# Who issues what in the opening of a three-layer attention kernel: the first pair's maximum rows, the first loads and the mask rows

## The chip, the cores and the metric

One Trainium2 chip, all 8 cores. Each core computes one element of the batch and shares nothing with the others. The metric is the device time of the slowest core, in microseconds (us), as the median of several runs.

## The reference, cut to what matters

```
x = x + tanh(g_xattn[0]) * xattn(layernorm(x), ctx, mask, L0 weights)     # layer 0, masked, over ctx
x = x + tanh(g_ffn[0])   * block(layernorm(x))                            # layer 1 (self-attention), then a
                                                                          # mixture of 8 experts ("swiglu")
x = x + tanh(g_xattn[1]) * xattn(layernorm(x), ctx, L1 weights)           # layer 2, over ctx
x = x + tanh(g_ffn[1])   * lora_experts(layernorm(x))                     # "lora"
# xattn and block's attention: 16 heads of 16; softmax(q k^T / 4) v, then Wo
# scores = where(mask, scores, -1e8) in layer 0
```

Per core x and ctx are 512 x 256, float32.

## The kernel before, in words

A matmul's float32 operands are split into a high part (rounded to fp32r) and a low part (the rest), and three products of parts stand in for one. ScalarE usually writes a high part, VectorE or GpSimd the low one by a subtraction.

**An attention layer** (`attention(layer)`, one function for each engine) begins with tasks in the order of `shared_schedule`: C (ctx transposed, layer 0 alone), T (normalised x transposed), K, Q. Then come 45 steps. The 16 heads are 8 pairs; a pair has 4 steps, one for each 128 query rows, and a step scores both heads of the pair ("sides"). VectorE takes the negated row maximum of each (`TENSOR_REDUCE`, L1339). For the first `DIRECT[layer]` pairs (1, 2, 2) the scores are made straight from the parts (`score_alone`, L808, in layer 0 after a two-row product for the mask, L796). From then on they read `q_stack` and `k_stack` (`score`, L824), in which the parts of a head lie interleaved over partitions, so that one matmul does the three products. These stacks are filled by DMAs from `qk_part` (`start_stack`, L371): 6 for Q and 6 for K in each half c of the heads, 24 a layer.

Eight steps later (`LAG`) the same pair is scored again, transposed, with its maxima as two more rows of `q_stack` (`score_again`, L853); ScalarE takes the exponential (L1130) and TensorE weighs V with it (`weigh`, L896). The maxima come there thus: GpSimd splits them (`split_max`), TensorE transposes them (task N, L699, pair 0 in step 5), ScalarE writes `max_rows` (in the memory of `gates_t`, L1048), and two DMAs (L450) carry them into `q_stack`. `score_again` of a pair's first step waits for `max_loaded[pair]`.

**SyncE's queue** issues nearly all DMAs, in program order, and waits in place: at the start consts, mask, ctx, the K, Q and V weights, the rest of consts, three `wo`; then, when GpSimd has made `fill_rows` (five operations and two waits for its own results, L521 to L528), four DMAs of mask and one rows into the stacks (`set_rows`, L438); then the 24 stack DMAs of the layer (side 1 of layer 0's K, half 0, is ScalarE's); and behind them `load_max` for pairs 0 to 7. In layer 1 the order is the same. In layer 2 K's stack DMAs are issued before the layer begins, and Q's follow as Q comes.

V's four tasks in layer 0 are at steps 4 to 7, two bias tasks B at steps 6 and 7 (`V_AT`, `B_AT`). V, B and N share one PSUM bank (`X_BANK`), so that each waits until the one before it has been read.

`keep_clock(n)` (L859) issues n matmuls of the identity with no use but to keep TensorE active.

## Time and profile before

| | us |
|---|---|
| median of 3 runs | 457.43 |
| all three | 457.43, 454.09, 488.82 |
| the profiled execution's own time | 459.96 |
| span of its slowest core (core 3), which the profile shows | 458.2 |
| spans of its cores 0 to 7 | 451.5, 433.4, 445.4, 458.2, 438.1, 438.2, 447.4, 436.3 |

On core 3 TensorE is busy 432.2 us (94%), VectorE 289.1 (63%), ScalarE 203.7 (44%), GpSimd 129.9 (28%). A busy TensorE is not a TensorE at full clock: the profile's granted clock of a stretch is 1.00 at 2.4 GHz and 0.50 at 1.2 GHz. The eight cores run one program on data of one shape, so a difference between their spans is one of clock or of DMA.

### The profile page before, as it was taken

The page shows a single profiled execution, that of the slowest core. Times are in us where ns is not written, and L with a number is a line of the kernel's source. Part 1 is how long each engine was busy: PE and PEld are TensorE (multiplying, and loading weights), DVE is VectorE, ACT ScalarE, POOL GpSimd, SP SyncE. Part 2 cuts the span into 40 slices and gives each one's busy share as a digit, 9 for nine tenths or more (in the row PEclk, how much of TensorE's full clock was granted, in tenths as well). Part 3 has the DMA queues.
Part 4 walks back from the last instruction along what each step waited for, and adds up shares of the span by engine and source line. Part 5 has one row for each costly group of instructions (what it writes and reads, how often), then busy time and mean ns, then how long its engine had stood idle before and what let it go on. Part 6 is the DMA issues. An engine that isn't in the chain of part 4 may idle for free.

```text
span 458.2 us, 7282 instructions; the slowest of 8 cores (433.4 to 458.2 us)
## 1 busy us (share of the span) xinstructions
PE 432.2 (94%) x2744; PEld 284.4 (62%) x2744; DVE 289.1 (63%) x547; ACT 203.7 (44%) x381; POOL 129.9 (28%) x150
## 2 busy tenths in 40 slices
PE   5969999999979999999999999999999989999997
PEld 4645334348643333457788888888889754444876
DVE  5673568525755545525797777777776698882355
ACT  2311568852315545866552243233311408886342
POOL 4604314002101110033654554463431024200002
PEclk9975579999985555999999999999999999999999
DMA  8670100040641100018003033030024230000001
GB/s 218 164 197 5 48 25 4 3 142 3 160 118 47 26 1 2 3 65 347 1 3 121 18 139 137 0 139 2 8 85 118 60 105 4 3 2 2 1 1 46
DMA packets 11670, 29.47 MB, mean 64 GB/s; under 512 B 1748, under 2 KB 3924, under 8 KB 10612
## 3 DMA queue, kind: packets, MB, share of 16 engines
q1 hardware_dynamic: 9860, 24.95, 17.5%
q10 hardware_dynamic: 1776, 4.06, 3.0%
q8 instruction: 22, 0.36, 0.3%
q14 instruction: 12, 0.10, 0.1%
HBM read 18.52 MB, written 0.52 MB: 42 GB/s over the span
## 4 chain that ended last, share of the span: by engine, by line
PE 85%; DVE 5%; ACT 3%; DMA 2%; SPq 2%; issue 2%; POOL 0%; DVEq 0%; ACTq 0%
PE ps L916 19%; PE ps L896 14%; PE ps L933 10%; PE ps L853 9%; PE ps L824 8%; PE ps L859 5%; PE ps L676 4%; PE ps L688 2%; PE ps L808 2%; ACT probs L1130 2%; SPq L371 2%; PE ps L705 1%; PE ps L872 1%; DVE neg_max L1339 1%; PE ps L716 1%
## 5 line engine op out<-in xcount | busy, mean ns | idle before, releaser
L1339 DVE TENSOR_REDUCE neg_max<-ps 128x1 f32<-128x512 f32 x192 | 123.3, 686 | 56.6 <-PE ps L824 51.1
L1130 ACT ACTIVATE probs<-ps 128x512 f32<-128x512 f32 x192 | 103.9, 595 | 58.8 <-PE ps L853 58.8
L896 PE MATMUL ps<-probs,v_aug 128*32 128x256 f32 x768 | 71.0, 453 | 1.3 <-ACT probs L1130 1.3
L1164 ACT ACTIVATE o_t<-ps 128x512 f32<-128x512 f32 x32 | 19.1, 598 | 81.2 <-PE ps L916 81.2
L853 PE MATMUL ps<-stacks 50*128 50x512 f32 (+1 forms) x192 | 50.3, 524 | 3.7 <-ACT probs L1130 3.7
L824 PE MATMUL ps<-stacks 48*128 48x512 f32 (+1 forms) x152 | 46.0, 601 | 3.9 <-DMA stacks<-qk_part 3.3
L859 PE MATMUL ps<-consts 128*128 128x128 f32 x276 | 43.2, 299 | 6.6 <-DMA consts<-in_consts 3.6
L576 POOL CAST max_parts<-neg_max 128x8 fp32r<-128x8 f32 x24 | 4.6, 190 | 153.6 <-DVE neg_max L1339 153.6
L916 PE MATMUL ps<-x_part,stacks 128*128 128x512 f32 x192 | 46.6, 392 | 0.0
L916 PE MATMUL ps<-x_part,odd_space 128*128 128x512 f32 x192 | 46.5, 391 | 0.0
L859 PEld LDWEIGHTS ps<-consts 128*128 128x128 f32 x276 | 38.4, 208 | 11.4 <-DMA consts<-in_consts 3.6
L824 PEld LDWEIGHTS ps<-stacks 48*128 48x128 f32 (+1 forms) x152 | 17.5, 227 | 41.3 <-DVE neg_max L1339 29.8
L896 PEld LDWEIGHTS ps<-probs,v_aug 128*32 128x32 f32 x768 | 16.9, 116 | 37.3 <-issue 20.3
L916 PEld LDWEIGHTS ps<-x_part,stacks 128*128 128x128 f32 x192 | 35.1, 188 | 7.2 <-ACT x_part L1034 0.2
L916 PEld LDWEIGHTS ps<-x_part,odd_space 128*128 128x128 f32 x192 | 35.1, 188 | 6.7
L853 PEld LDWEIGHTS ps<-stacks 50*128 50x128 f32 (+1 forms) x192 | 21.6, 221 | 17.2 <-ACT probs L1130 9.3
L933 PEld LDWEIGHTS ps<-stacks,qk_part 128*128 128x128 f32 x192 | 25.0, 191 | 1.6 <-POOL qk_part L617 0.4
L933 PE MATMUL ps<-stacks,qk_part 128*128 128x256 f32 x192 | 25.6, 283 | 0.0
L933 PE MATMUL ps<-odd_space,odd_hid 128*128 128x256 f32 x128 | 25.1, 282 | 0.0
L933 PEld LDWEIGHTS ps<-odd_space,odd_hid 128*128 128x128 f32 x128 | 20.8, 191 | 0.5
L808 PE MATMUL ps<-qk_part,odd_space 64*128 64x512 f32 x120 | 19.3, 426 | 1.2 <-DVE neg_max L1339 0.8
L1270 DVE RECIPROCAL rec<-ps 128x16 f32<-128x16 f32 x12 | 3.1, 258 | 26.6 <-PE ps L705 26.6
(174 smaller groups left out, 593.6 us busy)
## 6 DMA issues: line engine op xcount, KB each, us to landing
stacks<-qk_part SPq DMA_DIRECT2D x69, 128.0 KB, 2.9
probs<-in_exp_w SPq DMA_DIRECT2D x5, 1536.0 KB, 6.9
raw<-in_exp_w SPq DMA_DIRECT2D x2, 1536.0 KB, 7.5
w_raw<-in_att_w ACTq DMA_DIRECT2D x6, 256.0 KB, 2.7
raw<-in_exp_w ACTq DMA_DIRECT2D x1, 1536.0 KB, 8.0
raw<-in_lora_w SPq DMA_DIRECT2D x2, 512.0 KB, 3.9
w_raw<-in_att_w SPq DMA_DIRECT2D x3, 256.0 KB, 8.4
wo<-in_att_w SPq DMA_DIRECT2D x3, 256.0 KB, 9.1
```

Source lines behind the costliest of these rows:

```text
L371: eng.dma_start(dst[row:row + SHARED_ROW - 2:3, CP * c:CP * c + CP, :].bitcast(F32), qk_part[HALF * side:HALF * side + HALF, op, part, c, ...
L676: last = pe.matmul(out, w_part[wp][:, m, c, tile(i)], data[ap][:, c, :], start=(n, c) == (0, 0), stop=(n, c) == (K_PIECES - 1, NC - 1))
L808: last = pe.matmul(banks[side], q_alone[at, pair, qp, t * P:t * P + P], qk_part[at, 1, kp, 0, :], start=n == 0 and not MASKED_LAYER[layer] ...
L824: pe.matmul(ps[:, M_BANK[SIDES * i + side], :], q_stack[at, pair, t * P:t * P + P], k_stack[at, pair, :], start=True, stop=True).then_inc( ...
L853: pe.matmul(ps[:, E_BANK[SIDES * i + side], :], k_stack[at, pair, kt * P:kt * P + P], q_stack[at, pair, :], start=True, stop=True).then_in ...
L859: pe.matmul(ps[:, bank, 0:P], ident, ident, start=True, stop=True)
L896: last = pe.matmul(ps[at:at + VW, PV_BANK, cols], v_aug[:, kt, SIDES * pair + side, :], probs[:, (NT * pair + kt) % PROBS, side, QH * half ...
L916: last = pe.matmul(dst[:, f % 2, :], part(e, wp, which)[:, c * FF + f * P:c * FF + f * P + P], x_part[ap][:, c, :], start=k == 0, stop=k == 5)
L933: last = pe.matmul(ps_y[:, t % 2, 0:D], hid_part[e % 2][ap][:, f, t * P:t * P + P], part(e, wp, 2)[:, f * D:f * D + D], start=k == 0, stop ...
L1130: act.activation(probs[:, slot, side, :], ps[:, E_BANK[SIDES * e + side], :], ACT.Exp, scale=SCALE).then_inc(exped, 1)
L1164: act.activation(silu[:, f % 2, :], ps_g[:, f % 2, :], ACT.Silu).then_inc(silu_made, 1)
L1339: dve.tensor_reduce(neg_max[:, pair % 2, side, t:t + 1], ps[:, M_BANK[SIDES * i + side], :], AX.X, ALU.max, negate=True).then_inc(maxed, 1)
```

## The change

- Pair 0's two maximum-row DMAs, in each layer, are issued by ScalarE right after its copy N (`start_max`), and not by SyncE; SyncE keeps pairs 1 to 7.
- ScalarE's queue loads x and then the K and Q weights. SyncE, after consts, mask and ctx, waits until ctx has landed, and then loads V's weights, the rest of consts and `wo`.
- The mask rows come of one `tensor_scalar` on VectorE, ahead of its norm, with two levels from a table for each row; GpSimd's five operations are gone. GpSimd fills `v_aug` in their place, ahead of its wait for the normalised x.
- ScalarE takes C before it splits the K and Q weights, and splits V's after T. The high-part products of K and Q wait for the high part of the weight alone; the low part is waited for by the next pass.
- Of the stack DMAs in layer 0, ScalarE issues Q's high part, half 0 (4 DMAs), after its copy of Q for the direct scores, and no longer the three of K ahead of Q.
- Layer 0's V tasks are at steps 3 to 6. `keep_clock` counts: at the start 7, 4, 1 for 9, 3, 2; one more at each layer's step 8; one more at steps 5, 6 and 7 of layer 2.

The hunks that only repeat the above in other words (the call in `score_alone` that waits for `fill_made` 1 and not 5, and the constants' names) are cut:

```diff
@@ -60,7 +61,7 @@
-V_AT = {0: (4, 5, 6, 7), 1: (3, 4, 6, 7)}
+V_AT = {0: (3, 4, 5, 6), 1: (3, 4, 6, 7)}
 B_AT = (6, 7)
@@ -91,9 +92,9 @@
 WARM_CLOSING = 2
-WARM_AT_FIRST = {"C": 9, "T": 3, "K": 2}
+WARM_AT_FIRST = {"C": 7, "T": 4, "K": 1}
 NO_WEIGHING = [LAG] + [LAG + 8 * g + 1 for g in range(1, NG)]
-WARM_STEPS = ({}, {1: 1, 2: 1, 5: 1}, {i: 1 for i in range(LAG)})
+WARM_STEPS = ({}, {1: 1, 2: 1, 5: 1}, {i: 1 + (i > 4) for i in range(LAG)})
 WARM_PARTS = 4
@@ -344,18 +345,11 @@
+    STACKED_BY_ACT = (0, 0, 0, 0)
     STACK_DMAS = SIDES * (len(Q_ORDER) + len(K_ORDER))
-    STACKED_BY_ACT = [(0, 1)]
-
-    def stack_sides(layer, op, c, by_act):
-
-        if c == 0 and (layer, op) in STACKED_BY_ACT:
-            return (1,) if by_act else (0,)
-        return () if by_act else (0, 1)
-
-    def start_stack(eng, layer, op, c, part, by_act):
+    def start_stack(eng, layer, op, c, part):
@@ -365,13 +359,19 @@
         for r in range(len(order)):
-            for side in stack_sides(layer, op, c, by_act):
+            for side in range(SIDES):
                 if order[r] == part:
+    def start_max(eng, layer, i):
+        for side in range(SIDES):
+            row = HALF * side + max_row(layer)
+            eng.dma_start(q_stack[row:row + 2, i, :].rearrange("r (t q) -> r t q", t=NT).bitcast(F32),
+                          max_rows[2 * NT * side:2 * NT * side + 2 * NT, :].bitcast(F32)).then_inc(max_loaded[i], 16)
+
     def start_weights(eng, layer, kind):
@@ -428,7 +428,8 @@
             for part in range(2):
-                start_stack(sp, layer, op, c, part, False)
+                if (layer, op, c, part) != STACKED_BY_ACT:
+                    start_stack(sp, layer, op, c, part)
@@ -440,15 +441,11 @@
         def load_max(layer, i):
-
             if i in N_BY_DVE:
                 sp.wait_ge(x_act, x_act_of((layer, "N", i)))
-            for side in range(SIDES):
-                row = HALF * side + max_row(layer)
-                sp.dma_start(q_stack[row:row + 2, i, :].rearrange("r (t q) -> r t q", t=NT).bitcast(F32),
-                             max_rows[2 * NT * side:2 * NT * side + 2 * NT, :].bitcast(F32)).then_inc(max_loaded[i], 16)
+            start_max(sp, layer, i)
@@ -461,17 +458,17 @@
         sp.dma_start(c_in[:, :, :], tiles_of(ins["ctx"])).then_inc(ctx_loaded, 16)
-        for kind in KINDS_W:
-            start_weights(sp, 0, kind)
-        sp.dma_start(consts[:, CONST_FIRST:], ins["consts"][:, CONST_FIRST:]).then_inc(rest_loaded, 16)
-        for n in range(LAYERS):
-            sp.dma_start(wo[:, n], ins["att_w"][n, 3]).then_inc(wo_loaded, 16)
-                sp.wait_ge(fill_made, 5)
+                sp.wait_ge(ctx_loaded, 16)
+                start_weights(sp, 0, "V")
+                sp.dma_start(consts[:, CONST_FIRST:], ins["consts"][:, CONST_FIRST:]).then_inc(rest_loaded, 16)
+                for n in range(LAYERS):
+                    sp.dma_start(wo[:, n], ins["att_w"][n, 3]).then_inc(wo_loaded, 16)
+                sp.wait_ge(fill_made, 1)
                 set_rows(k_stack, SHARED_ROW, slice(FILL_AT, FILL_AT + 4))
@@ -490,7 +487,7 @@
                     load_stack(2, 0, c)
-            for i in range(PAIRS):
+            for i in range(1, PAIRS):
                 load_max(layer, i)
@@ -514,26 +511,14 @@
         pool.memset(one_rows[:, :].bitcast(F32), 1.0).then_inc(ones_made, 1)
-        rows = slice(0, FILL_AT + 4)
-        pick = const("fill_pick", rows)
-        pool.wait_ge(mask_loaded, 16)
-        pool.wait_ge(const_loaded, 16)
-        pool.tensor_scalar(fill_f[rows, :], mask_b[rows, :], -MASKED, MASKED, ALU.mult, ALU.add).then_inc(fill_made, 1)
-        pool.wait_ge(fill_made, 1)
-        pool.tensor_copy(fill_rows[rows, :], fill_f[rows, :]).then_inc(fill_made, 1)
-        pool.wait_ge(fill_made, 2)
-        pool.tensor_scalar(fill_f[rows, :], fill_f[rows, :], pick[:, 0:1], pick[:, 2:3], ALU.mult, ALU.add).then_inc(fill_made, 1)
-        pool.tensor_scalar(fill_rows[rows, :], fill_rows[rows, :].bitcast(F32), pick[:, 1:2], None, ALU.mult).then_inc(fill_made, 1)
-        pool.wait_ge(fill_made, 4)
-        pool.tensor_tensor(fill_rows[rows, :], fill_rows[rows, :].bitcast(F32), fill_f[rows, :], ALU.add).then_inc(fill_made, 1)
+        pool.memset(v_aug[:, :, :, :], 0.0).then_inc(v_set, 1)
+        pool.wait_ge(v_set, 1)
+        pool.memset(v_aug[:, :, :, HD:HD + 1], 1.0).then_inc(v_set, 1)
+        pool.wait_ge(v_set, 2)
         pool.wait_ge(normed, NT)
             low_weight(m)
-        pool.memset(v_aug[:, :, :, :], 0.0).then_inc(v_set, 1)
-        pool.wait_ge(v_set, 1)
-        pool.memset(v_aug[:, :, :, HD:HD + 1], 1.0).then_inc(v_set, 1)
-        pool.wait_ge(v_set, 2)
         for n, weights in enumerate(gate_weights):
@@ -669,6 +654,8 @@
                         pe.wait_ge(x_act, x_act_of(source))
+                        pe.wait_ge(w_high, 3 * stage + m + 1)
+                    if i == 0 and (wp, ap) == (1, 0):
                         pe.wait_ge(w_low, 3 * stage + m + 1)
@@ -846,7 +833,7 @@
             if i + LAG in NO_WEIGHING:
-                keep_clock(2, E_BANK[SIDES * i])
+                keep_clock(3 if i == 0 else 2, E_BANK[SIDES * i])
             rows = max_row(layer) + 2
@@ -1091,33 +1078,35 @@
                 act.dma_start(x_res[:, :, :], tiles_of(ins["x"])).then_inc(x_loaded, 16)
+                for kind in KINDS_W[:2]:
+                    start_weights(act, 0, kind)
                 act.wait_ge(const_loaded, 16)
                 act.activation(gates4[:, :], const("g"), ACT.Tanh).then_inc(gate_made, 1)
-                for m, kind in enumerate(KINDS_W):
+                for c in range(NC):
+                    take(0, "C", c)
+                for m, kind in enumerate(KINDS_W[:2]):
                     act.wait_ge(w_loaded[kind], 16)
                     act.activation(w_part[0][:, m], w_raw[:, m], ACT.Copy).then_inc(w_high, 1)
-                    if m == 0:
-                        for c in range(NC):
-                            take(0, "C", c)
-            low_of = None
             for kind, i, _ in before[layer]:
                 take(layer, kind, i)
+                if (layer, kind, i) == (0, "T", 1):
+                    act.wait_ge(w_loaded["V"], 16)
+                    act.activation(w_part[0][:, 2], w_raw[:, 2], ACT.Copy).then_inc(w_high, 1)
                 if kind == "Q" and i < DIRECT[layer]:
                     take_alone(layer, i)
-                if low_of is not None:
-                    start_stack(act, layer, low_of, 0, 1, True)
-                    low_of = None
+                if (layer, kind, i) == (0, "Q", 0):
+                    start_stack(act, *STACKED_BY_ACT)
                 if (layer, kind, i) == (2, "Q", 1):
                     act.activation(exp_early[:, :], pair_pick[:, 0:1], ACT.Exp)
-                if i == 0 and kind in "QK" and (layer, "QK".index(kind)) in STACKED_BY_ACT:
-                    low_of = "QK".index(kind)
-                    start_stack(act, layer, low_of, 0, 0, True)
             for i in range(STEPS):
                     take(layer, "N", N_AT.index(i))
+                    if i == N_AT[0]:
+                        act.wait_ge(x_act, x_act_of((layer, "N", 0)))
+                        start_max(act, layer, 0)
                 if i in O_COPY_AT[:NG - 1]:
@@ -1318,6 +1307,12 @@
             if layer == 0:
+                rows = slice(0, FILL_AT + 4)
+                levels = const("fill_levels", rows)
+                dve.wait_ge(const_loaded, 16)
+                dve.wait_ge(mask_loaded, 16)
+                dve.tensor_scalar(fill_rows[rows, :], mask_b[rows, :], levels[:, 0:1], levels[:, 1:2],
+                                  ALU.mult, ALU.add).then_inc(fill_made, 1)
                 norm(0, x_res, lambda t: dve.wait_ge(x_loaded, 16))
@@ -1504,12 +1499,12 @@
     put("fold", np.tile(np.eye(E0, dtype=np.float32), (P // E0, 1)))
-    pick = np.zeros((P, 3), np.float32)
-    pick[:, 1] = 1.0
+    levels = np.zeros((P, 2), np.float32)
     for at in (0, FILL_AT):
-        pick[at + 1] = (1.0, -1.0, 0.0)
-    pick[FILL_AT + 2:FILL_AT + 4] = (0.0, 0.0, 1.0)
-    put("fill_pick", pick)
+        levels[at] = (-MASKED_HIGH, MASKED_HIGH)
+        levels[at + 1] = (MASKED_HIGH - MASKED, MASKED - MASKED_HIGH)
+    levels[FILL_AT + 2:FILL_AT + 4] = (0.0, 1.0)
+    put("fill_levels", levels)
     put("pair_pick", (np.arange(P)[:, None] % CP == np.arange(max(DIRECT))).astype(np.float32))
```

## Rows read from the trace of the kernel before

**Rows 1.** The view of cores: span, mean granted clock

```profile
core 3: 458.2 us, clock 0.911
...
core 7: 436.3 us, clock 0.980
```

**Rows 2.** Timeline, TensorE, core 3: start, duration, then the instruction

```profile
111.10 1.48 PE L662 MATMUL ps<-consts,x_norm 128*128 128x128 f32 x8
...
212.56 1.46 PE L662 MATMUL ps<-consts,x_norm 128*128 128x128 f32 x8 [0.75 <-ACT v_aug L1043]
...
357.87 1.64 PE L662 MATMUL ps<-consts,x_norm 128*128 128x128 f32 x8 [0.21 <-DVE x_norm L1227]
```

**Rows 3.** The same, first two rows core 7, the last core 5

```profile
105.24 1.48 PE L662 MATMUL ps<-consts,x_norm 128*128 128x128 f32 x8
...
190.78 1.46 PE L662 MATMUL ps<-consts,x_norm 128*128 128x128 f32 x8 [0.75 <-ACT v_aug L1043]
...
98.28 1.47 PE L662 MATMUL ps<-consts,x_norm 128*128 128x128 f32 x8
```

**Rows 4.** The page's granted clock, core 3, 40 slices of 11.5 us

```profile
PEclk9975579999985555999999999999999999999999
```

**Rows 5.** Timeline, layer 1, core 3; in brackets the wait and who ended it

```profile
115.98 16.64 SPq L371 DMA_DIRECT2D stacks<-qk_part  x24
...
127.93 0.27 ACT L1048 ACTIVATE gates_t<-ps 16x128 fp32r<-16x128 f32 x1 [0.72 <-PE ps L699]
...
131.69 0.50 PE L824 MATMUL ps<-stacks 48*128 48x512 f32 x2
...
135.16 1.22 PE L859 MATMUL ps<-consts 128*128 128x128 f32 x4 [2.97 <-DMA stacks<-gates_t]
```

**Rows 6.** The chain that ended last, layer 1, core 3

```profile
133.37 1.75 DMA stacks<-gates_t
```

**Rows 7.** Windows: PE, PEld, DVE, ACT, POOL busy; clock, DMA share, GB/s; cores 3, 3, 7, 7, 3

```profile
128.00:132.00 4.00, 4.00 (x28) 2.74 (x26) 3.44 (x6) 0.82 (x3) 0.00 (x0) 1.00 0.60 170
...
136.00:182.00 46.00, 45.35 (x237) 16.29 (x236) 23.45 (x37) 22.79 (x45) 7.04 (x14) 0.50 0.07 19
...
130.00:134.00 4.00, 3.99 (x19) 1.57 (x19) 1.29 (x2) 2.31 (x5) 0.00 (x0) 0.50 0.22 67
...
136.00:185.00 49.00, 47.20 (x406) 21.83 (x402) 30.70 (x52) 37.28 (x73) 11.89 (x22) 1.00 0.10 33
...
376.00:430.00 54.00, 51.94 (x439) 24.09 (x439) 34.90 (x59) 38.53 (x76) 9.43 (x18) 1.00 0.01 2
```

**Rows 8.** Timeline, core 3: two steps of layer 1, two steps of layer 2

```profile
142.34 0.63 PE L853 MATMUL ps<-stacks 50*128 50x512 f32 x2
...
144.50 0.63 PE L853 MATMUL ps<-stacks 50*128 50x512 f32 x2
...
379.56 0.39 PE L853 MATMUL ps<-stacks 50*128 50x512 f32 x2
...
380.85 0.40 PE L853 MATMUL ps<-stacks 50*128 50x512 f32 x2
```

**Rows 9.** Timeline of the start, core 3: GpSimd's first mask operation, VectorE's norm

```profile
5.44 0.61 POOL L521 TENSOR_SCALAR fill_f<-mask_b 68x512 f32<-68x512 uint8 x1 [4.52 <-DMA mask_b<-in_mask]
...
9.10 0.16 DVE L128 SCALAR_TENSOR_TENSOR small<-small 128x4 f32<-128x4 f32 x1
...
9.29 1.22 DVE L130 SCALAR_TENSOR_TENSOR small<-small 128x4 f32<-128x4 f32 x1
```

**Rows 10.** Layer 0, core 3: timeline three times, then the chain

```profile
8.99 1.06 PE L657 MATMUL ps<-consts,h_res 128*128 128x128 f32 x8 [1.17 <-DMA h_res<-in_ctx]
...
10.52 6.19 SPq L438 DMA_DIRECT2D stacks<-fill_rows  x4
...
28.93 0.80 PE L824 MATMUL ps<-stacks 50*128 50x512 f32 x2 [3.34 <-DMA stacks<-qk_part]
...
29.72 1.58 PE ps L688 x6
```

More of the change, by code:

```diff
@@ L35 @@
 MASKED = -1e8 / SCALE
+MASKED_HIGH = -float(762 * 2 ** 19)
 RSQRT_SEED, RSQRT_GAIN, RSQRT_OFFSET = 0x5F1FFFF9, 0.703952253, 2.38924456
@@ L103 @@
 CONST_PARTS = [("ident", P), ("bq", 2 * NC), ("bk", 2 * NC), ("ln1", NC), ("ln2", NC), ("gate_w", NC * E0),
-               ("wg", NC * E1), ("g", 4), ("bg", 1), ("iota", 8), ("pair_pick", max(DIRECT)), ("fill_pick", 3), ("fold", E0),
+               ("wg", NC * E1), ("g", 4), ("bg", 1), ("iota", 8), ("pair_pick", max(DIRECT)), ("fill_levels", 2), ("fold", E0),
                ("bv", 2 * NC * P), ("bo", 2 * D)]
@@ L789, in score_alone @@
                 if layer == 0:
-                    pe.wait_ge(fill_made, 5)
+                    pe.wait_ge(fill_made, 1)
                     pe.wait_ge(ones_made, 1)
```

## The prediction

> **What bounds the kernel now.** I read the cores first: one program, one shape, and yet core 3 takes 458.2 us and core 7 436.3, with mean granted clocks of 0.911 and 0.980 [rows 1]. The metric is the slowest core, so the question is where core 3 loses 22 us. The normalised x is transposed once at the head of every stage, and those rows cut the span into stages [rows 2, 3]. Layer 0 lasts to 111.10 on core 3, 105.24 on core 7, 98.28 on core 5. Layer 1 takes 212.56 - 111.10 = 101.5 us on core 3 and 190.78 - 105.24 = 85.5 on core 7. What follows takes 458.2 - 212.56 = 245.6 and 436.3 - 190.78 = 245.5: nothing there tells the cores apart. All the difference lies in layers 0 and 1.
>
> The page's clock row says what it is: core 3 runs at half clock in slices 3 to 5 and again in 12 to 15, and nowhere else [rows 4]. Layer 1 shows the moment. SyncE issues the layer's 24 stack DMAs one after another, from 115.98 to 132.62, 0.69 us each; ScalarE has written pair 0's maximum rows at 127.93 + 0.27 = 128.20, but their two DMAs are behind the 24 in the queue. TensorE ends step 8's first scores at 132.19, waits 2.97 us, and goes on at 135.16, when the second of the two has landed [rows 5, 6]. Before that wait the granted clock is 1.00 (2.4 GHz); after it, from 136 to 182, it is 0.50 (1.2 GHz). Core 7 has the same wait, is at 0.50 from 130 to 134 and back at 1.00 from 136 on [rows 7]; the other six cores have the wait and the fall too, and come back after anything between. What a step costs is in the distance of its transposed scores: 144.50 - 142.34 = 2.16 us at half clock, 380.85 - 379.56 = 1.29 at full [rows 8]. Layer 2 is the control: the same loop, with pair 0's maximum DMAs behind no such backlog, and 1.00 throughout its steps from 376 on [rows 7]. So what bounds layer 1 is a queue of DMA issues, 3 us of it directly and up to 18 through the clock.
>
> **The change, part by part.**
>
> Maximum rows in layer 1. ScalarE can issue from 128.3. Two issues take it to 129.7 at the stack DMAs' 0.69 us each; with the 1.75 us that the landing took [rows 6] they are there at 131.4. TensorE wants them at 132.2, so there is 0.8 us to spare and the 2.97 us wait goes. What is late next: the stacks of half 0 were there in time for step 8's scores (no wait at 131.69 [rows 5]), and pair 1's maximum rows are wanted four steps later, at 137, with SyncE free from 132.6. ScalarE's queue behind the two issues holds V's copies and no exponential yet, so at most 1.4 us moves there, under TensorE's own work. If the wait goes, I take it that the clock stays, by layer 2's example. Then layer 1 takes, by core 7, 85.5 - 3.0 - 2.4 (some 6 us at half clock, by a loss of 0.87 in 2.16, or 0.40) = 80.1; by core 3, 101.5 - 3.0 - 0.40 x 47 = 79.7. I take 80.4, as a few things are never perfect: **-21.1 us on core 3**, 5 on core 7. Bounds: -21.8 if all of it goes, -3.0 if the clock falls anyway, 0 if the rows land no sooner.
>
> The start of layer 0. GpSimd's mask operations leave the time of VectorE's norm. There a tiny operation takes 0.16 us alone, but 1.22 beside one of GpSimd's [rows 9]: 1.06 us regained at that one, and I count as much again for all the others. The one mask operation comes ahead of the norm: it starts when the mask lands, at 5.44, and I price it by GpSimd's operation on the same rows, 0.61 [rows 9]; between 0.2 and 1.2 us on VectorE. Net -1.0 us for the normalised x, between -1.9 and +0.2. GpSimd's `v_aug` fill lies in the first microseconds, where it waits for DMAs anyway. No K stack issues ahead of Q on ScalarE bring Q another 1 to 2 us forward. Together the direct scores begin some 3 us sooner.
>
> But they don't set the end. The first scores from the stacks do: TensorE waits 3.34 us for them, until 28.93 [rows 10]. SyncE could begin with the stacks only at 10.52 + 6.19 = 16.71, when the mask rows' DMAs had been issued. Now five issues (V, rest, three `wo`) stand behind ctx, which had landed at 8.99 [rows 10], and ahead of those four: at up to the 0.69 us of a stack issue each, these start at 11 to 12.5, and SyncE reaches the stacks at 17 to 19. It then issues 8 of half 0 and not 9, and ScalarE 4, not 3. Each microsecond of delay in that queue is one at 28.93. I put the first stacked scores where they were, between -2.5 and +7 (the 7 is 1.5 MB of loads moved into the stack copies' time, at the 170 to 200 GB/s that such stretches reach [rows 7]). So the 3 us won in front become 3 us more of waiting, of which V's first task, now at step 3, fills its own length. That task is off the later path: 1.58 us at half clock [rows 10]. **-1.6 us**, bounds -6 and +7. In layer 0 the maximum rows were not waited for, and their move costs and gives nothing: ScalarE waits for TensorE there. The half-clock time of layer 0 I leave as it is.
>
> The warming matmuls. Two calls' worth cost 1.22 us at half clock [rows 5], so one costs 0.6 there and 0.3 at full: three extra at step 8 and three in layer 2's steps, the latter half covered by VectorE's maxima: **+1.2 us** (0.3 to 2.1). Those at the start lie under waits for DMAs.
>
> Sum on the profiled execution: 459.96 - 21.1 - 1.6 + 1.2 = 438.5. Core 3 stays the slowest, since layer 0 alone now tells the cores apart. The profiled execution is 2.5 us over the median of the runs shown (459.96 against 457.43), so 436.0.
>
> The Trainium skill, in DMA: Bandwidth & Descriptors, section Issuing engines are not separate DMA queues, speaks against the main gain: DMAs of all engines run on the same 16 DMA engines, and another issuer saves only the sequencer's time, "usually small relative to the DMA itself". By that page the sum would have 0 in place of -21.1.
>
> **The rivals.** *The rows land no sooner.* The two small DMAs of ScalarE could be served behind the stack copies in flight. Then TensorE still goes on at 135 and the clock falls: 459.96 - 1.6 + 1.2 - 2.5 = 457. Against it: the 16 engines' share is 0.60 there [rows 7], not full, and it was 16.6 us of issuing, 24 times 0.69, that the rows waited for, against 1.75 for landing [rows 5, 6]. It is what the skill's sentence would mean here, and the row says the sequencer is not small in this place.
>
> *The clock falls without the wait.* Something else in layer 1 (short gaps between steps) lets it fall on one core. Then -21.1 shrinks to between -3 and -14: 443 to 454, say 450. Against it: layer 2, and 1.00 up to the very wait. For it: eight draws, of which the slowest counts.
>
> *Layer 0 gets its clock too*, or the slowest core fares there as core 5 did, 98.28 in place of 111.10 [rows 3]: 436 - 12.8 = 423. For it: less idle time at the start. Against it: the wait for the stacks grows.
>
> *Slower.* SyncE's stack issues in layer 0 come 7 us late. It is one queue: ctx, five loads, four mask-row DMAs of 1.5 us each, stacks. It costs 7 us of waiting and another 4 by 10 us more at half clock. It decides only if layer 1's half-clock time stays as well, that is where the gain there is under 11 us: 459.96 + 11 - 3 + 1.2 - 2.5 = 467.
>
> **How the numbers follow.** A measurement of this kernel can tell about 2% from no change, 9.1 us: faster is below 448.3, slower above 466.6. The forecast (429 to 443) has 0.55; layer 0's clock repaired as well (420 to 429) 0.17; the clock falling anyway 0.16, half of it below 448; the rows no sooner 0.08; slower 0.04. Faster 0.80, same 0.16, slower 0.04. The range of 420 to 449 leaves out the upper half of the second rival, the first and the last: 0.2.
>
> **What would show it.** In the changed profile: no wait for a maximum DMA before layer 1's step 8 and two ScalarE issues at its copy N; layer 1 from transpose to transpose about 80 us on all cores, with the clock row all nines there; half clock in layer 0 alone. Tiny VectorE operations of 0.16 us in the first norm; the first stacked scores still at 27 to 31 us, behind a wait of 3 to 6. The stages after layer 1 within 1 us of 245.5. I am wrong if the clock row shows fives in layer 1 on any core without a wait ahead of them, or if the stacks of layer 0 come after 32.

## The result, and the profile after

The changed kernel takes 436.93 us (median of 4 runs, 436.61 to 447.67), the kernel before 458.14 in the runs beside it (4 runs, 454.09 to 488.82). The medians differ by 4.6%. Some executions of either kernel fall in a slower state, with a lower clock on some of the cores; without these the ratio is 0.956 with an interval of 0.948 to 0.965: 4.4% faster. The gain is not the same on every chip: runs 8 and 12 below, with the same kernel, have 3.9% and 1.5% by the medians. The forecast was 436.0, in a range of 420 to 449. The profiled execution took 436.61 us, 23.35 less than the one before; its slowest core is now core 2, with core 1 beside it. The view of cores (span, mean granted clock), against [rows 1]:

```profile
core 1: 434.8 us, clock 0.979
core 2: 434.8 us, clock 0.983
core 3: 433.6 us, clock 0.987
...
core 7: 431.7 us, clock 0.984
```

Core 3 gave up 24.6 us and core 7 only 4.6: of the 22 us between them 1.9 are left. The transposes that open each stage, core 2 (start, duration, instruction), against [rows 2, 3], and under them the page's row of the granted clock, against [rows 4]:

```profile
106.77 1.48 PE L647 MATMUL ps<-consts,x_norm 128*128 128x128 f32 x8
...
187.74 1.47 PE L647 MATMUL ps<-consts,x_norm 128*128 128x128 f32 x8 [0.75 <-ACT v_aug L1030]
```

```profile
PEclk9995999999999999999999999999999999999999
```

Layer 1 takes 187.74 - 106.77 = 81.0 us, on core 2 and on each of the other seven (80.95 to 81.02); before, it took 85.4 to 101.9. What follows takes 434.8 - 187.74 = 247.1, against 245.6. The fives of layer 1 have gone from all eight clock rows. What is left is in layer 0: each core has a stretch at 0.50 that begins between 30 and 34 us and ends between 40 and 48. Layer 1's moment on core 2, as a timeline, against [rows 5]:

```profile
111.65 16.51 SPq L365 DMA_DIRECT2D stacks<-qk_part  x24
...
123.61 0.27 ACT L1035 ACTIVATE gates_t<-ps 16x128 fp32r<-16x128 f32 x1 [0.72 <-PE ps L686]
...
123.91 1.30 ACTq L372 DMA_DIRECT2D stacks<-gates_t  x2
...
127.38 0.50 PE L811 MATMUL ps<-stacks 48*128 48x512 f32 x2
127.81 0.94 PE L846 MATMUL ps<-consts 128*128 128x128 f32 x6
```

SyncE still issues for 16.5 us, to 128.16. ScalarE's two issues leave at 123.91 and end at 125.21, and TensorE goes from the scores at 127.38 into its warm matmuls (those of `keep_clock`) at 127.81 and on, with no wait. The windows of core 2 (busy time of PE, PEld, DVE, ACT, POOL; then clock, DMA share, GB/s), against [rows 7]:

```profile
28.00:34.00 6.00, 0.80 (x6) 0.60 (x6) 3.53 (x6) 0.71 (x2) 0.40 (x2) 0.73 1.06 208
...
36.00:44.00 8.00, 7.17 (x24) 5.01 (x24) 3.07 (x5) 1.42 (x4) 0.00 (x0) 0.50 0.23 53
...
136.00:182.00 46.00, 44.16 (x379) 20.62 (x377) 27.55 (x48) 34.87 (x68) 10.26 (x19) 1.00 0.08 26
```

From 136 to 182 the clock is 1.00, and TensorE puts 379 matmuls through where core 3 put 237 at 0.50 [rows 7].

The front of layer 0 went otherwise than foreseen. First three more rows of the kernel before, from the timeline of core 3 around [rows 9], then the same core of the changed kernel, first its norm, then what answers to [rows 10]:

```profile
5.17 1.41 DVE L1203 BATCH_NORM_STATS2 stats<-x_res 128x6 f32<-128x256 f32 x4 [5.17 <-DMA x_res<-in_x]
...
7.03 0.59 DVE L1215 TENSOR_SCALAR small<-mean_var 128x4 f32<-128x4 f32 x1
...
10.75 1.38 DVE L1227 TENSOR_SCALAR x_norm<-x_res,mean_var,small 128x256 f32<-128x256 f32 x4
```

```profile
6.77 0.54 DVE L1314 TENSOR_SCALAR fill_rows<-mask_b,consts 68x512 fp32r<-68x512 uint8 x1 [6.77 <-DMA mask_b<-in_mask]
7.23 1.40 DVE L1192 BATCH_NORM_STATS2 stats<-x_res 128x6 f32<-128x256 f32 x4
...
9.08 0.17 DVE L1204 TENSOR_SCALAR small<-mean_var 128x4 f32<-128x4 f32 x1
...
10.47 0.17 DVE L131 SCALAR_TENSOR_TENSOR small<-small 128x4 f32<-128x4 f32 x1
...
10.87 1.38 DVE L1216 TENSOR_SCALAR x_norm<-x_res,mean_var,small 128x256 f32<-128x256 f32 x4
```

```profile
10.40 1.94 PE L642 MATMUL ps<-consts,h_res 128*128 128x128 f32 x8 [3.34 <-DMA h_res<-in_ctx]
...
12.55 6.23 SPq L439 DMA_DIRECT2D stacks<-fill_rows  x4
```

The tiny operations take 0.17 now, so from the first of them to `x_norm` it is 10.87 - 9.08 = 1.79 us, against 10.75 - 7.03 = 3.72 before. But the statistics start at 7.23 and not at 5.17 (when x had landed), since the mask operation ahead of them waits for the mask, and that landed at 6.77 and not at 5.44. The last step of the norm, which writes `x_norm`, starts at 10.87, against 10.75: nothing won. The context landed at 10.40, against 8.99; the mask rows are issued to 18.78, against 16.71. The first stacked scores start at 33.24 on core 3, against 28.93 [rows 10]; on core 2:

```profile
34.38 0.80 PE L811 MATMUL ps<-stacks 50*128 50x512 f32 x2 [5.58 <-DMA stacks<-qk_part]
```

Over the eight cores that start lies at 30.4 to 34.4 (median 33.2), before at 27.9 to 32.1 (30.1); the direct scores start at a median of 22.1, before 22.2. That delay of 3.1 us is itself uneven from one execution to the next: the same kernel has medians of 31.5 in both runs 8 and 12, and the front of the kernel before has 29.8 and 29.7 in runs 1 and 3. Layer 0 takes 102.7 to 107.1 us (mean 105.7), before 98.3 to 111.1 (mean 105.0).

### The profile page after: what moved, and what is told of

It is laid out like the page before. It is cut to its first block, busy times and chain, and to the rows that moved or that the text cites. A ratio compares the mean times of both kernels' runs of the same rounds, so it can differ in the third digit from the quotient of the medians.

```text
span 434.8 us, 7294 instructions; the slowest of 8 cores (430.6 to 434.8 us)
## 1 busy us (share of the span) xinstructions
PE 406.4 (93%) x2752; PEld 279.3 (64%) x2752; DVE 287.7 (66%) x548; ACT 204.0 (47%) x381; POOL 125.1 (29%) x145
## 4 chain that ended last, share of the span: by engine, by line
PE 84%; DMA 4%; DVE 4%; ACT 3%; issue 2%; SPq 2%; POOL 1%; DVEq 0%; ACTq 0%
PE ps L903 20%; PE ps L883 12%; PE ps L920 11%; PE ps L840 8%; PE ps L811 7%; PE ps L846 6%; PE ps L663 3%; PE ps L795 3%; PE ps L675 3%; ACT probs L1119 2%; DMA h_res<-in_ctx 2%; DMA stacks<-qk_part 2%; PE ps L647 2%; PE ps L692 2%; PE ps L859 1%
## 5 line engine op out<-in xcount | busy, mean ns | idle before, releaser
L883 PE MATMUL ps<-probs,v_aug 128*32 128x256 f32 x768 | 60.1, 390 | 1.3 <-ACT probs L1119 1.3
L840 PE MATMUL ps<-stacks 50*128 50x512 f32 (+1 forms) x192 | 43.3, 450 | 4.5 <-ACT probs L1119 4.5
L811 PE MATMUL ps<-stacks 48*128 48x512 f32 (+1 forms) x152 | 37.9, 495 | 6.1 <-DMA stacks<-qk_part 5.6
L811 PEld LDWEIGHTS ps<-stacks 48*128 48x128 f32 (+1 forms) x152 | 14.6, 187 | 34.4 <-DVE neg_max L1334 22.9
L883 PEld LDWEIGHTS ps<-probs,v_aug 128*32 128x32 f32 x768 | 15.7, 108 | 29.4 <-ACT probs L1119 20.7
L840 PEld LDWEIGHTS ps<-stacks 50*128 50x128 f32 (+1 forms) x192 | 18.2, 183 | 16.9 <-ACT probs L1119 9.3
L1401 DVE TENSOR_TENSOR o_raw<-o_t,ps 128x512 f32<-128x512 f32 x16 | 11.0, 687 | 14.0 <-PE ps L903 14.0
```

What stands on the lines that cost most here:

```text
L811: pe.matmul(ps[:, M_BANK[SIDES * i + side], :], q_stack[at, pair, t * P:t * P + P], k_stack[at, pair, :], start=True, stop=True).then_inc( ...
L840: pe.matmul(ps[:, E_BANK[SIDES * i + side], :], k_stack[at, pair, kt * P:kt * P + P], q_stack[at, pair, :], start=True, stop=True).then_in ...
L883: last = pe.matmul(ps[at:at + VW, PV_BANK, cols], v_aug[:, kt, SIDES * pair + side, :], probs[:, (NT * pair + kt) % PROBS, side, QH * half ...
```

## The experiments

Twelve runs were made (two of them, 8 and 12, of the changed kernel as it is), in three groups of four; a group shares a chip and the runs of the kernel before. "Stages" below are from transpose to transpose as above, and stage times are those of the one execution that was profiled. The first median is the run's, the one it is set against that of the kernel before in its group, if nothing else is said. Of the twelve medians only those of runs 8 and 10 fell where the main theory put them; most of the others came out higher, with a long stretch at a lower clock on some core, so the stage times and the clock carry the argument, and not the medians.

**1. The kernel before with pair 0's maximum rows alone on ScalarE.**

```diff
-            for i in range(PAIRS):
+            for i in range(1, PAIRS):
                 load_max(layer, i)
...
                     take(layer, "N", N_AT.index(i))
+                    if i == N_AT[0]:
+                        act.wait_ge(x_act, x_act_of((layer, "N", 0)))
+                        start_max(act, layer, 0)
```

> The kernel before, with one part of the change alone: pair 0's maximum rows are issued by ScalarE in every layer. Theory (the queue of 24 issues and the clock after its wait are the gain): layer 1 takes 80 to 82 us on every core, no half clock there, and the slowest core is set by layer 0 (98 to 111) plus 81 plus 245.5: 435 to 441 us in all, nearly the whole gain of the change. Rival (the rows land no sooner from another queue): the wait and the half clock stay, 455 to 459. Rival (the clock falls without the wait): layer 1 at 83 to 98 on some core, 443 to 455.

441.79 us against 455.35, 3.0% by the medians; the interval of the ratio, 0.954 to 0.989, does not clear the 2% that would make it faster beyond doubt. Layer 1 takes 80.65 to 80.70 us on all eight cores. The timeline of core 3 shows the two issues in the middle of SyncE's backlog, and the window of core 5, its slowest, shows the clock:

```profile
118.75 0.27 ACT L1051 ACTIVATE gates_t<-ps 16x128 fp32r<-16x128 f32 x1 [0.72 <-PE ps L702]
119.05 1.31 ACTq L378 DMA_DIRECT2D stacks<-gates_t  x2
```

```profile
128.00:185.00 57.00, 55.00 (x457) 25.39 (x456) 38.66 (x64) 40.95 (x81) 9.84 (x23) 1.00 0.16 39
```

The stages after layer 1 take 245.6 and layer 0 101.9 to 112.7 (mean 107.0), as before within its scatter. These two issues alone repair layer 1. On the same chip the whole change took 451.60 (run 12), more than this one edit.

**2. The changed kernel with those rows back on SyncE**, the reverse edit.

> The changed kernel, with pair 0's maximum rows given back to SyncE behind the 24 stack DMAs. Theory: the wait of some 3 us before layer 1's step 8 is back on all cores, the clock falls to half after it, layer 1 takes 85 to 102 us depending on the core, and the total is 452 to 460. Rival (the other parts brought the gain): under 442.

462.57 us (448.22 to 471.87), against 455.35 (452.06 to 463.13). Layer 1 is back at 87.7 to 94.4 us, and so is the wait: 2.4 to 3.5 us on six cores, 0.9 and 1.0 on cores 2 and 3. Core 0's timeline and window, and the wait of core 2:

```profile
128.38 1.28 PE L846 MATMUL ps<-consts 128*128 128x128 f32 x6 [3.28 <-DMA stacks<-gates_t]
```

```profile
135.21 1.09 PE L846 MATMUL ps<-consts 128*128 128x128 f32 x6 [0.87 <-DMA stacks<-gates_t]
```

```profile
120.00:160.00 40.00, 36.35 (x211) 15.15 (x207) 22.11 (x36) 17.64 (x37) 7.04 (x14) 0.66 0.16 50
```

All that the rest of the change does is in this kernel, and its median is not below that of the kernel before. Together with run 1 that shows one edit to be the cause of layer 1's gain. Cores 2 and 3 are another case: they show a clock of 0.81 from 20 us on (see run 12), no 0.50 in layer 1, and a layer 1 of 87.7 and 87.8.

**3. The kernel before, with the wait in layer 1 filled.** The rows come as late as ever; TensorE runs 26 more warm matmuls ahead of them (the number in the call counts pairs of matmuls in the trace, here and below).

```diff
+FILL_LAYER1 = 13
...
             pair, kt = i // NT, i % NT
+            if layer == 1 and i == 0:
+                keep_clock(FILL_LAYER1)
             if kt == 0:
                 pe.wait_ge(max_loaded[pair], 16 * SIDES * (layer + 1))
```

> The kernel before with one edit: 13 more matmuls of the identity on TensorE in layer 1 just before it waits for pair 0's maximum rows, about 3 us at full clock, the length of the wait. The rows land when they did. Theory (the clock falls because TensorE idles there): no half clock in layer 1, layer 1 takes 83 to 85 us on all cores (80.4 and the 3 us that the wait still costs), total 438 to 444. Rival (the clock falls there for another reason, such as load): half clock stays, 454 to 460.

449.57 us against 455.35. The profiled execution took 440.21, the other three 449.5 to 451.1, and of those there is no trace. Core 3's timeline and window:

```profile
130.48 3.62 PE L862 MATMUL ps<-consts 128*128 128x128 f32 x30
134.03 0.50 PE L856 MATMUL ps<-stacks 50*128 50x512 f32 x2
```

```profile
136.00:182.00 46.00, 44.23 (x390) 18.77 (x382) 31.41 (x53) 36.23 (x71) 7.83 (x18) 1.00 0.06 18
```

Layer 1 takes 83.3 to 83.7 us on all cores: 2.6 to 3.0 more than in run 1, and no half clock. So the delay itself is worth some 2.8 us (at most, as the matmuls that fill it take 3.62 and no wait is left), and the rest of the loss, up to 18 us in the kernel before, comes with TensorE's standing still: with the same late rows and no standing, no core's clock fell there.

**4. The changed kernel, with the wait for layer 0's first stacked scores filled** by 44 matmuls.

```diff
+FILL_LAYER0 = 22
...
             pair, t = i // NT, i % NT
+            if layer == 0 and i == NT * DIRECT[0]:
+                keep_clock(FILL_LAYER0)
             if t == 0 and (pair == DIRECT[layer] or pair % CP == 0):
                 pe.wait_ge(stack_loaded[pair // CP], 16 * STACK_DMAS * (layer + 1))
```

> The changed kernel with 22 more matmuls of the identity, some 5 us, ahead of the wait for layer 0's first stacked scores (4 to 6 us in the changed kernel's profile, with half clock for some 10 us after it). Theory: the half clock of layer 0 goes and gives back 0.4 of 10 us: layer 0 four us shorter, total 431 to 434. Rival: the filling delays the scores where the stacks land sooner, or the clock falls at another place of layer 0, and nothing is gained: 436 to 439.

448.41 us against 455.35, and mixed. Cores 2, 3, 6 and 7 have no stretch at half clock any more in layer 0: layer 0 100.8 to 103.5, spans 428.6 to 431.3. Cores 0, 1, 4 and 5 run at 0.81 from about 20 us on through both layers (layer 0 110 to 114, layer 1 87). The fill starts only after 26 us, so it did not bring that about; run 12 comes back to it.

**5. The changed kernel with the loads on SyncE as before**, and no wait for the context.

```diff
-                sp.wait_ge(ctx_loaded, 16)
-                start_weights(sp, 0, "V")
+                for kind in KINDS_W:
+                    start_weights(sp, 0, kind)
...
-                for kind in KINDS_W[:2]:
-                    start_weights(act, 0, kind)
```

> The changed kernel, but the K, Q and V weights, the rest of the constants and wo are issued by SyncE in the order of the kernel before, right behind the context, with no wait for the context. In the changed kernel the context landed at 10.4 us on core 3 and the mask at 6.77, against 8.99 and 5.44 before. Theory one (two weights queued beside x on ScalarE's queue take DMA time from the context and the mask, and the wait for the context then holds the mask rows): context back at 8.5 to 9.5 us, mask rows issued from 9 to 10 instead of 12.6, stack transfers from about 17.5, first stacked score about 2 us sooner (28 to 32), layer 0 shorter by 1.5 us, median about 435. Theory two (where the loads are queued does not matter, the front is set by VectorE and the weight copies): context and stacks within 0.5 us of the changed kernel, time within 1 us of it. Layer 1 stays at 81 us by both.

Theory one held for the front, though the edit changes two things at once (whose queue the two weights are on, and whether SyncE waits for the context), and this run can't tell them apart. The mask landed at 5.2 to 8.2, the context was used at 8.0 to 11.1, and the first stacked scores start at 27.9 to 30.6 (median 29.2), 2.3 us sooner than in the changed kernel on the same chip (run 8: mask at 5.9 to 8.1, context at 9.9 to 11.5, scores at a median of 31.5). Eight cores' layer 0 had a median of 103.7, against 105.5 in run 8. Yet the time was 442.47, against 439.00 in run 8. Windows of core 4 and then core 2 of this run:

```profile
28.00:30.00 2.00, 0.50 (x2) 0.18 (x2) 2.00 (x5) 0.23 (x1) 0.00 (x0) 1.00 0.99 220
...
50.00:60.00 10.00, 10.00 (x57) 3.06 (x55) 5.50 (x9) 4.61 (x9) 2.22 (x4) 0.50 0.08 29
60.00:70.00 10.00, 9.68 (x55) 3.98 (x53) 4.82 (x9) 5.09 (x10) 2.22 (x4) 0.50 0.09 28
70.00:80.00 10.00, 9.64 (x82) 4.07 (x80) 9.32 (x15) 8.02 (x16) 4.95 (x7) 0.98 0.01 2
```

```profile
38.00:40.00 2.00, 2.00 (x5) 1.33 (x6) 1.29 (x2) 0.37 (x1) 1.45 (x2) 0.50 0.00 0
40.00:44.00 4.00, 3.76 (x25) 1.66 (x23) 2.58 (x4) 2.07 (x6) 3.81 (x7) 0.96 0.15 42
```

Both cores stand for 1.7 us between 26 and 30 and then fall to 0.50, core 2 at 30 and core 4 at 33. Core 2 is back at 40, core 4 at 70, though TensorE is 94% busy or more on both from 38 on. Core 4's layer 0 takes 113.1 us, core 2's 100.7. The length does not go by the wait either: core 1 waited 4.1 us and was back after 7. As far as these traces tell, the length of a fall is a draw for each core, and the slowest of eight is the time.

**6. The changed kernel with the mask rows ahead of the wait for the context.**

```diff
+                sp.wait_ge(fill_made, 1)
+                set_rows(k_stack, SHARED_ROW, slice(FILL_AT, FILL_AT + 4))
+                set_rows(q_stack, SHARED_ROW, ones)
                 sp.wait_ge(ctx_loaded, 16)
```

> The changed kernel, but SyncE issues the four mask row transfers as soon as the rows are made (about 7 to 9 us), ahead of the wait for the context and of the loads of V, the other constants and wo. Theory one (the 6.2 us of issuing of the mask rows, begun at 12.6, is what holds the stack transfers to 19.0): the stacks start at 18.4, when the first part of the keys is made, so only 0.6 us sooner; first stacked score 0.5 to 1 us sooner, layer 0 shorter by 0 to 1 us; V and wo are issued some 3 us later, which costs nothing unless a wait for them appears. Theory two (the stacks are held by the rate of the stack transfers alone): no change in the stacked score, and if V is late, layer 0 longer by up to 3 us. Median 435 to 437 by the first, 437 to 440 by the second.

442.26 us, against 439.00 in run 8 (three executions between 437.6 and 443.8, and one, the profiled one, of 451.79). The rows are issued from 7.1 to 8.9, yet the stacks start at 18.9 to 21.5, later than in run 8 (18.2 to 20.2), as V and the other loads now stand between; first stacked scores at 30.3 to 34.0. The 0.6 us that theory one allowed is not there. Core 6 of this execution has the longest stretch of all: 0.50 from 22 to 92 us, and a layer 0 of 122.1.

**7. The changed kernel with the warm matmuls of layer 2 and of the first weighing as before.**

```diff
-WARM_STEPS = ({}, {1: 1, 2: 1, 5: 1}, {i: 1 + (i > 4) for i in range(LAG)})
+WARM_STEPS = ({}, {1: 1, 2: 1, 5: 1}, {i: 1 for i in range(LAG)})
...
-                keep_clock(3 if i == 0 else 2, E_BANK[SIDES * i])
+                keep_clock(2, E_BANK[SIDES * i])
```

> The changed kernel with the counts of its warm matmuls in layer 2 (steps 5 to 7) and at the first weighing as in the kernel before. The stages after layer 1 took 246.7 to 247.1 us in the changed kernel and 245.5 to 246.6 in the kernel before. If the warm matmuls are pure cost: these stages back at 245.5 to 246.0, the median 1 us lower, about 436. If they hold the clock somewhere: a half clock appears in layer 2 or ahead of it and the time goes up by several us.

On cores 0, 2 and 3 of the profiled execution the later stages take 246.2 to 246.4 us, and layer 1 takes 80.7 to 80.8 on all: 0.65 and 0.24 less than in run 8, so the matmuls cost 0.9 (the 0.24 with a doubt: runs 5 and 9, which keep them, have a layer 1 of 80.7 too). But two of its cores fell to half clock in layer 2. Core 7's window against core 6's:

```profile
360.00:385.00 25.00, 24.68 (x131) 8.74 (x129) 13.04 (x21) 12.18 (x25) 5.37 (x7) 0.50 0.01 2
```

```profile
360.00:385.00 25.00, 23.89 (x216) 10.27 (x208) 21.25 (x34) 20.41 (x40) 6.81 (x11) 1.00 0.01 2
```

That cost 19 us on core 7 and 9 on core 1, and the median was 444.08, against 439.00 in run 8. Cores 4 and 2 of run 3, which has the counts of before too, fall in the same way near 350 and 355, for some 17 and 3 us. So of the four profiled kernels with the old counts (the kernel before and runs 1, 3 and 7) four cores of 32 fell in layer 2, and of the ten with the new ones none of 80. That speaks for the added matmuls as an insurance at 0.9 us; with four cases, in two executions, I call it likely and not shown.

**8. The changed kernel again**, on the chip of runs 5 to 7.

> The changed kernel as it is, on the same chip as the others of this group, so that they have a common mark: 435 to 439 us, layer 1 at 81 us on every core, layer 0 between 102 and 108.

439.00 us (437.18 to 439.67) against 456.88. Layer 1 80.99 to 81.02 on all cores, layer 0 101.4 to 110.0 (mean 105.3). On cores 6 and 7 the stages behind layer 1 take 250.9 and 250.5 us and not 247.0: each has two stretches of some 16 us, in the mixture of experts, at a granted clock of 0.81. One of them, in a window of core 6:

```profile
230.00:240.00 10.00, 10.00 (x51) 8.86 (x50) 5.75 (x8) 2.72 (x6) 3.63 (x3) 0.81 0.00 0
```

**9 and 10. Loads on SyncE, and the wait filled with 16 or 32 matmuls**: run 5's edit and run 4's, the latter with `keep_clock(8)` and `keep_clock(16)`.

> The changed kernel with the loads back on SyncE (as in the run that had that alone) and 8 warm matmuls (each 128x128x128 on the constants, 0.22 to 0.24 us at the full clock) in front of the wait for the first stacked score of layer 0. With the loads alone, TensorE stood for 1.5 to 4.9 us of that wait, the clock then fell to 0.50 on every core, and stayed there from 7 us (most cores) up to 37 us (core 4, 33 to 70 us), which set the time of the slowest core. Theory one (TensorE standing there makes the clock fall, as in layer 1): 8 matmuls fill 1.9 us of the wait, the half clock goes on the cores with the short waits and stays on the others: layer 0 at 100 to 104 on most cores, median 436 to 440. Theory two (the clock falls for another reason): the half clocks as before, median 442, or 2 us worse by the added matmuls.

> The same with 16 warm matmuls (3.7 us at the full clock) in front of that wait. Theory one: no core has a half clock in layer 0, layer 0 at 100 to 103 on all eight cores, the slowest core at 430 to 432 and the median 432 to 434, the fastest of all kernels here. Theory two: half clocks stay, 440 or more. Third possibility, from the run with 22 of them on the changed kernel: cores in pairs show a granted clock of 0.81 from about 20 to 185 us; they would then have layer 0 at 110 to 114, layer 1 at 87, and the median would be 447.

With 16 matmuls: 443.42 us against 458.67. Most cores gain (core 3 has a layer 0 of 98.8), but the clock still falls to 0.50 on all eight, for 4 us to 38, and core 2 draws the longest: 113.2. What falls is not only the cores that still wait. Core 2 has no wait left ahead of its first stacked scores, and only 0.63 us behind them:

```profile
27.80 1.95 PE L849 MATMUL ps<-consts 128*128 128x128 f32 x16
29.68 0.50 PE L814 MATMUL ps<-stacks 50*128 50x512 f32 x2
30.81 0.94 PE L676 MATMUL ps<-w_part,c_part 128*128 128x256 f32 x6 [0.63 <-issue]
```

Cores 3, 4 and 6 are like it and fall too, for some 4 to 7 us. So in layer 0 the wait for the stacks is not the whole cause, and which of the remaining gaps it takes is not shown. With 32: 433.68 us (430.34 to 449.78), the lowest median of all kernels. Its cores, and core 3's timeline:

```profile
core 0: 427.5 us, clock 0.999
core 1: 425.9 us, clock 0.999
core 2: 428.5 us, clock 0.996
...
core 7: 427.9 us, clock 0.995
```

```profile
25.68 3.73 PE L849 MATMUL ps<-consts 128*128 128x128 f32 x32
29.34 0.50 PE L814 MATMUL ps<-stacks 50*128 50x512 f32 x2
```

Layer 0 is at 98.1 to 101.0, with no stretch at half clock in it on any core, layer 1 at 80.7 to 81.0, and all eight spans lie within 2.6 us. Against 458.67 of the kernel before in its group that is 5.4% by the medians, and against 451.60 of the changed kernel there 4.0%. The changed kernel's 436.93 on the chip of the result is 0.7% above it, which is within the noise.

**11. The changed kernel with layer 0's V tasks at steps 4 to 7.**

```diff
-V_AT = {0: (3, 4, 5, 6), 1: (3, 4, 6, 7)}
+V_AT = {0: (4, 5, 6, 7), 1: (3, 4, 6, 7)}
```

> The changed kernel with the four value projections of layer 0 back at steps 4, 5, 6 and 7 instead of 3, 4, 5 and 6. The prediction put their move at 1.6 us for layer 0 because TensorE has something to do ahead of the wait for the first stacked score. Theory one (it does fill that wait): undone, the first stacked score waits 1.5 to 2 us longer, the half clock is at least as long, layer 0 is 1 to 3 us longer, median 438 to 441. Theory two (it only swaps work within the wait): the stacked score starts at the same time (30 to 34) and layer 0 changes by less than 1 us.

454.92 us against 451.60 of run 12. The wait for the first stacked scores has a median of 4.8 us over the cores, against 3.5, and their start one of 32.6, against 31.5. These differences prove nothing: the changed kernel itself has waits with medians of 5.2, 3.9 and 3.5 in its three profiled executions. What is steady is the time from the start of the direct scores to the start of the wait: at full clock 5.5 us here (cores 4 and 5), as in the kernel before, and 6.4 in the changed kernel. So V's first task fills 0.9 us of the wait, its own length at full clock. The times say little, as most cores of both ran at the clock that run 12 shows.

**12. The changed kernel once more**, on the chip of runs 1 to 4 and 9 to 11.

> The changed kernel as it is, as a mark for this group on this chip: 435 to 440 us, layer 1 at 81 us on every core, layer 0 between 101 and 110. If the granted clock of 0.81 belongs to a chip and not to the warm matmuls, it shows here too when it shows in the others.

451.60 us (449.46 to 486.70) against 458.67: in this group the change gained 7 us, not 20. Layer 1 takes 86.4 to 87.3 us on all cores, with no wait in it. The window of core 4:

```profile
60.00:100.00 40.00, 38.56 (x297) 15.89 (x295) 22.50 (x39) 27.59 (x54) 6.82 (x12) 0.81 0.15 48
...
128.00:180.00 52.00, 50.31 (x384) 23.11 (x384) 36.96 (x59) 33.88 (x68) 8.60 (x22) 0.81 0.13 43
```

The granted clock is 0.81, neither of the two levels, from about 20 us through layers 0 and 1, apart from stretches at 0.50 in layer 0; from 190 us on it is 1.00 everywhere. So the 0.81 of run 4 is no work of its fill. In these two layers it shows in every profiled execution of a kernel with the K and Q weights on ScalarE's queue on this chip (runs 2, 4, 11, 12), on two to eight cores, in none of those with them on SyncE (1, 3, 9, 10), and in none of runs 5 to 8 or of the changed kernel's first profile. On the chip of runs 5 to 8 the level shows too, but behind layer 1 and for some 16 us at a time: on cores 4 and 5 of run 6, 4 to 7 of run 7, 6 and 7 of run 8. Some timed executions of runs 3, 9 and 10 have cores with a mean clock of 0.92 to 0.93 and a span near 445, as cores at 0.81 do, so the queue is not the whole of it; why it comes is open.

## Why the prediction was right, and where it wasn't

**Layer 1: right, in mechanism and size.** -21.1 us on core 3 was forecast and 101.5 - 81.0 = 20.5 came; every core now takes the same 81.0, 0.6 above the 80.4 that was put down. Runs 1, 2 and 3 show the edit, its reverse, and the split into 2.8 us of wait and the rest of clock. The rival that the rows land no sooner is refuted. The Trainium skill (DMA: Bandwidth & Descriptors, Issuing engines are not separate DMA queues) says that another issuer saves only the sequencer's time, usually small beside the transfer; here it was just that time that was saved, and it was not small: 16.5 us of issuing stood ahead of two DMAs of 4 KB. *The clock falls without the wait* did not happen: no profile without the wait has a five in layer 1. A third level did come, for which the prediction had no case: 0.81 in layer 1, and 87 us for it.

**The start of layer 0: the step that failed.** "Together the direct scores begin some 3 us sooner" came to 0.1 by the medians, and the first stacked scores, put "where they were", came 3.1 later by the medians and up to 34.4, past the 32 that was named as a mark of being wrong (though inside the bounds of -2.5 to +7). Three terms were mis-sized.

The norm was put at -1.0 and came to +0.1 on core 3. The tiny operations gave back 1.9, near the 2.1 counted. But the mask operation cost 7.23 - 5.17 = 2.1, where the net leaves 1.1 for it: it was taken to start at 5.44, as before, and the mask landed at 6.77 on that core (6.7 to 9.0 on all), while x had let the statistics start at 5.17. Its duration, 0.54, was right; its wait was not.

The loads are the second. That two more loads, issued at 1.25 us beside x, take DMA time from mask and context was in no term of the prediction. In run 5, with these loads back on SyncE's queue, mask and context come 0.7 and 0.8 us sooner by the medians, and the first stacked scores 2.3; that run also leaves out the wait for the context, so the 2.3 is for the two together. The Trainium skill's rule for this (DMA: Bandwidth & Descriptors, Queues, rings and completion order) is that each DMA engine takes turns between the queues that have work for it; the later mask and context agree.

The third is in the prediction's own sum. It has SyncE at the stacks "at 17 to 19", against 16.71, and each microsecond there as one at 28.93, which makes +0.3 to +2.3 and not 0; on core 3 the mask rows' issues ended at 18.78. (Its upper bound of +7 rests on 1.5 MB of loads; the five behind the context are 1.1 MB by the page of the profile.)

**Layer 0's share: right by luck.** -1.6 was forecast; core 3 to core 2 gave -4.3, but the mean over cores went up by 0.7, from 105.0 to 105.7. What changed is the longest draw of half clock, and with the same kernel run 8 drew 110.0; run 5 drew 113.1 with an earlier stack. "The half-clock time of layer 0 I leave as it is" was the right choice for want of anything better: a size that can't be predicted for one execution. Nor does core 3 stay the slowest, as was forecast. As the median's distance from the forecast, 0.9 us, hangs on these draws, it is luck as well; the 20.5 of layer 1 is not.

**The warm matmuls: right in size.** +1.2 forecast; run 7 gives 0.65 in the later stages and 0.24 in layer 1, 0.9 together. The later stages went from 245.6 to 247.1, and the 0.8 that are left there have no cause that a run isolates; "within 1 us of 245.5" was missed by 0.6.

**V at step 3:** it fills 0.9 us of the wait (run 11). The 1.6 assumed is what the same task takes at half clock; whether layer 0 is shorter by as much, no run shows.

**The sum.** Core 3 before to core 2 after: -4.3 in layer 0, -20.5 in layer 1, +1.4 after it, -23.4 together, against a forecast of -21.5. The first stacked scores came 3 us later, yet the mean of layer 0 rose by 0.7 only; V's task, done ahead of the wait, can account for up to 1.6 of the difference, the rest I have not separated.

## What to carry to other kernels

A wait of 3 us on TensorE can cost 20 (layer 1 of the kernel before: 85.4 to 101.9 us, against 80.7 in run 1), and by a different amount on each core. So look first for waits that are followed by half clock, and remove them or fill them with harmless matmuls; be generous, as 16 were too few in layer 0 even on cores whose wait they covered, and 32 did on all eight. A transfer of 4 KB that someone waits for does not belong behind a backlog of 24 issues: give it to an engine whose queue is short. When an operation is moved ahead of others in an in-order queue, its cost is its wait for its own input and its duration, and that wait has to be read with the change's own loads in it. Test the parts of a change one by one: here one of them brought the gain in layer 1, and on one chip it alone gained 3.0% (run 1) and all parts together 1.5% (run 12).

## What the runs showed of the hardware

- The return to full clock has no fixed delay: 10 us at 0.50 on one core and 37 on another in one execution (run 5), with TensorE busy on both, after the same wait of 1.7 us; 46 us and more in layer 1 before [rows 7].
- A granted clock of 0.81 exists: for 160 us on end on two to eight cores of one chip, and for some 16 us at a time on two to four cores of another. The Trainium skill (TensorE: Matmul & The Clock Gate, Seeing it yourself) describes a limiter at 13/16 for a whole die once three of its cores run dense matmuls. The level agrees; here two cores of a die had it while the other two ran at 1.00 (run 4), and in layers 0 and 1 of runs 5 to 8 the same dense matmuls on all eight cores never ran at 0.81.
- Filling the wait for layer 0's stacks costs little even where the data is there first: the stacked scores started at 28.6 to 31.4 us (median 29.8) with 32 matmuls in front of them, in run 10, and at 27.9 to 30.6 (29.2) without, in run 5.
